# A two-layer transformer, two batches interleaved: attention units opened earlier, a closing chain moved, and turns put into the value bank

## What was changed

- The first 19 units (EARLY: one group of first scores, maxima, their turning) of an odd batch's attention are run inside the last units of the even batch's attention before it, one for one, from the unit at which that one has no first scores left; the odd attention then begins at its 20th unit.
- The closing of a mixture (turn of the summed experts, residual, layer norm, store; six units) is a generator of its own. That of the even batch runs beside the first six units of the odd batch's mixture, and the next stages wait for less of it.
- The turn of a group's value sums goes into bank A2, which held them, at unit 1 of the next group, and the division to unit 3; each attention gets four units more. The freed bank B7 serves the second scores of the first and third attention, which have three and two banks in place of two and one.
- The tables of the orders (PACE) are new for all four pairings.

```diff
+TURN_AT, NORM_AT, TURNS = 1, 3, 4
+L0_UNITS = LEAD + GROUPS * SLOTS + TURNS
+EARLY = SLOTS
...
+MOE_TAIL = LN_UNITS + 1
+LEAD_FROM = 2 * PRELUDE + 4 + GROUPS * SLOTS
...
 PACE = {
-    ("l0_odd", "ffn"): (0.8721, [(27, 0.980), (38, 1.067), (38, 1.000), (7, 0.997)],
-        [(10, 1.000), (32, 1.148), (99, 1.000)]),
+    ("l0_odd", "ffn"): (0.8922, [(8, 1.231), (20, 1.375), (40, 1.000), (20, 1.141), (2, 0.812), (5, 1.010)],
+        [(1, 0.959), (9, 0.648), (124, 1.000), (2, 0.971), (5, 1.567)]),
...
-    ("l0", "moe"): (1.0019, [(12, 1.018), (4, 1.303), (27, 1.116), (38, 0.985), (38, 1.088), (7, 0.717)],
-        [(3, 0.906), (32, 2.327), (32, 1.000), (3, 0.643), (5, 1.000)]),
+    ("l0", "moe"): (0.9290, [(12, 0.963), (4, 1.000), (27, 1.279), (20, 1.771), (20, 2.152), (20, 0.761), (20, 1.000), (2, 0.676), (5, 0.815)],
+        [(3, 0.543), (16, 1.000), (16, 1.148), (16, 1.000), (16, 0.866), (3, 0.996), (5, 1.000)]),
 }
...
+def with_lead(even, lead):
+    for u, _ in enumerate(even):
+        if LEAD_FROM <= u < LEAD_FROM + EARLY:
+            next(lead)
+        yield
...
+    alone("l0", with_lead(l0((0, 0), first=True), l0((0, 1), first=True, lead=True)))
     with eng.Fori(0, pairs) as p:
...
+        side_by_side("gla", gla((p, 1)), "moe", experts, begun, kept=MOE_TAIL)
         with eng.If(p < pairs - 1):
-            side_by_side("l0", l0((0, 2)), "moe", moe((0, 1), refill=True))
-    alone("moe", moe((pairs - 1, 1)))
+            experts = whole_moe((0, 1), refill=True)
+            begun = begin_beside(moe_tail((0, 0)), experts, MOE_TAIL)
+            side_by_side("l0", with_lead(l0((0, 2)), l0((0, 3), lead=True)), "moe", experts, begun)
+    experts = whole_moe((pairs - 1, 1))
+    begun = begin_beside(moe_tail((pairs - 1, 0)), experts, MOE_TAIL)
+    alone("moe", experts, begun)
...
+            if batch[1] == 3:
+                return A0, n
             if batch[1] == 2:
-                return (A0, B7)[n % 2], n - 1
+                return ((A0, B7)[n % 2], n - 1) if u < LEAD - 1 else (A0, n)
...
-        def st_bank(first, j):
-            return ((A1, B6)[j % 2], j - 1) if first else (A1, j)
-        def turn_bank(first):
-            return B7 if first else A1
+        def st_bank(batch, first, j):
+            if batch[1] == 2:
+                return (A1, B7)[j % 2], j - 1
+            return ((A1, B6, B7)[j % 3], j - 2) if first else (A1, j)
+        def sum_bank(batch):
+            return B3 if batch[1] else B7
...
                 elif which == 2:
                     eng.wait_ge(s["gla_done"], counter((pair, 1))("gla_done", 1))
+                    eng.wait_ge(s["moe_var"], counter((pair, 0))("moe_var", 1))
...
-                    eng.wait_ge(s["moe_done"], counter((pair, 0))("moe_done", 1))
+                    eng.wait_ge(s["moe_mul"], counter((pair, 0))("moe_mul", EM))
...
-                            if g and not first:
-                                pe.wait_ge(s["o_norm"], at("o_norm", g))
...
                             if kt == 0 and g:
-                                pe.wait_ge(s["o_sb"], at("o_sb", g))
+                                pe.wait_ge(s["o_norm"], at("o_norm", g))
...
-                        if i == SLOTS - 1:
-                            pe.wait_ge(s["o_sb"], at("o_sb", g + 1))
-                            if g and first:
-                                pe.wait_ge(s["o_norm"], at("o_norm", g))
-                            turn_tiles(bank[turn_bank(first)], lambda t: tiles_a[:, 4 + g % 2, t * P:(t + 1) * P]).then_inc(s["o_t"], 1)
+                        if i == TURN_AT and g:
+                            pe.wait_ge(s["o_sb"], at("o_sb", g))
+                            turn_tiles(bank[A2], lambda t: tiles_a[:, 4 + (g - 1) % 2, t * P:(t + 1) * P]).then_inc(s["o_t"], 1)
...
+            def moe_tail(batch):
+                at = counter(batch)
                 pe.wait_ge(s["moe_acc"], at("moe_acc", 1))
-                turn_tiles(bank[B3], lambda t: tiles_b[:, 5, t * P:(t + 1) * P]).then_inc(s["mo_t"], 1)
+                turn_tiles(bank[sum_bank(batch)], lambda t: tiles_b[:, 5, t * P:(t + 1) * P]).then_inc(s["mo_t"], 1)
...
+def its_units(batch, lead):
+    return range(EARLY) if lead else range(EARLY if batch[1] % 2 else 0, L0_UNITS)
```

More of the change, by code:

```diff
@@ L143, in unit_order, with begin_beside @@
     return order
-def alone(name, stage):
-    units = sum(1 for _ in stage)
-    assert units == len(UNIT_TIMES[name]), (name, units, len(UNIT_TIMES[name]))
[L152 to L159, removed]
+def begin_beside(tail, stage, units):
+    for _ in range(units):
+        next(tail)
+        next(stage)
+    return units
@@ L160, in side_by_side, with alone @@
+def alone(name, stage, begun=0):
+    units = begun + sum(1 for _ in stage)
+    assert units == len(UNIT_TIMES[name]), (name, units, len(UNIT_TIMES[name]))
+def side_by_side(name_a, stage_a, name_b, stage_b, begun=0, kept=0):
+    for turn in unit_order(name_a, name_b, begun, kept):
         next(stage_a if turn == "a" else stage_b)
-    over = [(name_a, stage_a)] if keep_tail else [(name_a, stage_a), (name_b, stage_b)]
+    over = [(name_a, stage_a)] if kept else [(name_a, stage_a), (name_b, stage_b)]
@@ L162, in side_by_side @@
     for name, stage in over:
         assert next(stage, None) is None, name
-    return stage_b
-def two_by_two(eng, pairs, l0, ffn, gla, moe):
-    alone("l0", l0((0, 0), first=True))
-    with eng.Fori(0, pairs) as p:
-        tail = side_by_side("l0_odd", l0((p, 1)), "ffn", ffn((p, 0)), keep_tail=True)
-        tail = side_by_side("gla", gla((p, 0)), "ffn", ffn((p, 1)), tail, keep_tail=True)
-        side_by_side("gla", gla((p, 1)), "moe", moe((p, 0)), tail)
-        with eng.If(p < pairs - 1):
-            side_by_side("l0", l0((0, 2)), "moe", moe((0, 1), refill=True))
-    alone("moe", moe((pairs - 1, 1)))
+def with_lead(even, lead):
[3 more added lines that the diff above has]
+        yield
+    assert u + 1 == len(UNIT_TIMES["l0"]) and next(lead, None) is None
@@ new lines, in two_by_two, with whole_moe @@
+def two_by_two(eng, pairs, l0, ffn, gla, moe, moe_tail):
+    def whole_moe(batch, refill=False):
+        return itertools.chain(moe(batch, refill), moe_tail(batch))
+    alone("l0", with_lead(l0((0, 0), first=True), l0((0, 1), first=True, lead=True)))
+    with eng.Fori(0, pairs) as p:
+        first, second, experts = ffn((p, 0)), ffn((p, 1)), moe((p, 0))
+        side_by_side("l0_odd", l0((p, 1)), "ffn", first, kept=LN_UNITS)
+        begun = begin_beside(first, second, LN_UNITS)
+        side_by_side("gla", gla((p, 0)), "ffn", second, begun, kept=LN_UNITS)
+        begun = begin_beside(second, experts, LN_UNITS)
+        side_by_side("gla", gla((p, 1)), "moe", experts, begun, kept=MOE_TAIL)
+        with eng.If(p < pairs - 1):
+            experts = whole_moe((0, 1), refill=True)
[4 more added lines that the diff above has]
+    alone("moe", experts, begun)
@@ L329, in load_tokens, with l0 @@
                 sp.dma_start(x_tok[:, par], src).then_inc(s["tok_in"], 16)
-            def l0(batch, first=False):
+            def l0(batch, first=False, lead=False):
                 at, par, b = counter(batch), batch[1] % 2, number(batch)
@@ L382, in l0 @@
                     yield from waits(4)
-                else:
+                elif not lead:
                     load_tokens(at, par, b)
-                for u in range(GROUPS * SLOTS + LEAD):
+                for u in its_units(batch, lead):
                     g, i = divmod(u, SLOTS)
@@ L411, in l0 @@
                     yield
+                if lead:
+                    return
                 if par == 0:
@@ L449, in moe @@
                         load_channels(2)
-                yield from waits(tail - 1)
+                yield from waits(tail - MOE_TAIL)
+            def moe_tail(batch):
+                at, par, b = counter(batch), batch[1] % 2, number(batch)
+                yield from waits(MOE_TAIL - 1)
                 sp.wait_ge(s["moe_done"], at("moe_done", 1))
@@ L456, in moe @@
                 yield
-            two_by_two(sp, B // 2, l0, ffn, gla, moe)
+            two_by_two(sp, B // 2, l0, ffn, gla, moe, moe_tail)
         def proj_bank(i):
@@ L543, in _, with l0 @@
             pool.memset(f_q[:], 0.0).then_inc(padded, 1)
-            def l0(batch, first=False):
+            def l0(batch, first=False, lead=False):
                 at, par = counter(batch), batch[1] % 2
+                if lead:
+                    yield from waits(EARLY)
+                    return
                 pool.wait_ge(s["tok_in"], at("tok_in", 16))
@@ L571, in moe, with moe_tail @@
             def moe(batch, refill=False):
-                yield from waits(len(UNIT_TIMES["moe"]))
-            two_by_two(pool, B // 2, l0, ffn, gla, moe)
+                yield from waits(len(UNIT_TIMES["moe"]) - MOE_TAIL)
+            def moe_tail(batch):
+                yield from waits(MOE_TAIL)
+            two_by_two(pool, B // 2, l0, ffn, gla, moe, moe_tail)
```

(61 more changed lines are left out.)

18 lines of the change are left out of this document (10 added, 8 removed), and 2 rows, old and new, of the table PACE.

## What the kernel has to compute

```python
x = layernorm(x + L0_attn(x))  # 16 heads of 8, rms-normed q and k, softmax over 512 keys
x = layernorm(x + L0_ffn(x))   # 8 causal heads; of 8 value and 8 output experts a gate picks one per token and head
x = layernorm(x + L1_attn(x))  # gated linear attention with a scan along the tokens
x = layernorm(x + L1_ffn(x))   # mixture of 8 experts, 128 -> 512 -> 128, the best 2 weighted
...
attn = softmax(einsum('bqhd,bkhd->bhqk', q, k) * scale)            # L0_attn
h = relu(einsum('bsd,edh->ebsh', x, W1) + b1[:, None, None, :])    # L1_ffn
out = einsum('bse,ebsd->bsd', routed, einsum('ebsh,ehd->ebsd', h, W2) + b2[:, None, None, :])
```

## Baseline

| what | before |
|---|---|
| time, median of 3 | 1257.35 us (1256.41 to 1259.36) |
| profiled execution: own time / span | 1254.14 us / 1252.4 us |
| TensorE busy / mean granted clock | 1103.7 us (88%) / 0.952 |
| VectorE, ScalarE busy | 744.2 us (59%), 517.5 us (41%) |
| row maxima (L1305), 256 of them | 168.9 us, 684 ns each |
| exponentials of attention (L993), 256 | 149.7 us, 596 ns each |
| chain that ended last, by engine | PE 75%, DVE 10%, issue 6%, ACT 5%, DMA 3% |

### Its profile

One profiled execution on the slowest core, in us unless ns is written; L12 is line 12 of the kernel. 1 busy time (PEld: TensorE's weight loads), 2 busy tenths in 40 slices (PEclk: granted clock), 3 DMA queues, 4 the chain that ended last, 5 costly groups with the idle time before them and its releaser, 6 DMA issues.

```text
span 1252.4 us, 17158 instructions
## 1 busy us (share of the span) xinstructions
PE 1103.7 (88%) x4696; PEld 536.9 (43%) x4696; DVE 744.2 (59%) x1759; ACT 517.5 (41%) x1069; POOL 29.5 (2%) x31
## 2 busy tenths in 40 slices
PE   3886999998989989977879869999979999899797
PEld 1122434543356644643323333354433665456442
DVE  4863966535687656756754258664439866476512
ACT  3264246552324415224356531656440443242243
POOL 2000000000000000000000000000001000000000
PEclk8698999998999999997999979999999999899898
DMA  3514000000010010004200140000000100100000
GB/s 108 173 61 159 2 2 3 2 2 0 1 68 2 2 68 1 1 18 117 79 21 1 50 160 2 2 1 2 2 1 16 53 1 1 68 1 1 11 1 9
DMA packets 18818, 39.73 MB, mean 32 GB/s; under 512 B 3430, under 2 KB 15462, under 8 KB 17110
## 3 DMA queue, kind: packets, MB, share of 16 engines
q1 hardware_dynamic: 18716, 38.51, 9.8%
HBM read 30.91 MB, written 7.59 MB: 31 GB/s over the span
## 4 chain that ended last, share of the span: by engine, by line
PE 75%; DVE 10%; issue 6%; ACT 5%; DMA 3%; DVEq 0%; SPq 0%; ACTq 0%
PE bank L583 69%; DVE m_tok L1305 3%; PE bank L770 3%; PE bank L588 3%; ACT probs_a L993 2%; DMA experts<-w_in 1%; DVE vals L1385 1%; DMA k_scr<-probs_a 1%; DVE x_tok L1238 1%; DMA region<-k_scr 1%; DVE tiles_b L1431 1%; ACT tiles_a L997 0%; ACT f_q L1029 0%; DVE tiles_b L1643 0%; ACT tiles_b L1161 0%
## 5 line engine op out<-in xcount | busy, mean ns | idle before, releaser
L583 PE MATMUL bank<-region 128*128 128x128 f32 (+3 forms) x1120 | 258.6, 337 | 49.1 <-ACT probs_a L993 14.7
L1305 DVE TENSOR_REDUCE m_tok<-bank 128x1 f32<-128x512 f32 x256 | 168.9, 684 | 92.2 <-PE bank L583 91.5
L583 PEld LDWEIGHTS bank<-region 128*128 128x128 f32 (+2 forms) x1120 | 124.2, 149 | 228.8 <-DVE m_tok L1305 72.4
L993 ACT ACTIVATE probs_a<-bank 128x512 f32<-128x512 f32 x256 | 149.7, 596 | 171.4 <-PE bank L583 170.7
L1154 ACT ACTIVATE probs_b<-bank,b1c 128x512 f32<-128x512 f32 x128 | 88.0, 688 | 144.6 <-PE bank L583 144.6
L1431 DVE TENSOR_TENSOR tiles_b<-bank,tiles_b 128x512 f32<-128x512 f32 x128 | 88.3, 690 | 94.1 <-PE bank L583 93.5
L583 PE MATMUL bank<-probs_b,experts 128*128 128x512 f32 x256 | 133.7, 604 | 8.8 <-DMA region<-k_scr 6.7
L583 PE MATMUL bank<-tiles_b,experts 128*128 128x512 f32 x256 | 136.4, 614 | 0.1
L583 PE MATMUL bank<-x_chan,experts 128*128 128x512 f32 x256 | 136.1, 615 | 0.0
L583 PE MATMUL bank<-experts,x_chan 128*128 128x512 f32 x256 | 123.0, 604 | 2.0 <-DVE vals L1385 1.5
L1064 ACT ACTIVATE p_ring<-p_ring,f_negmax 128x128 f32<-128x128 f32 (+3 forms) x128 | 71.5, 559 | 81.8 <-DVE f_negmax L1404 80.9
(11 more groups left out here) (214 smaller groups left out, 1131.2 us busy)
## 6 DMA issues: line engine op xcount, KB each, us to landing
experts<-w_in SPq DMA_DIRECT2D x4, 2048.0 KB, 8.0
experts<-ve_in SPq DMA_DIRECT2D x2, 2048.0 KB, 7.7
experts<-oe_in SPq DMA_DIRECT2D x2, 2048.0 KB, 12.4
region<-q_scr SPq DMA_DIRECT2D x4, 864.0 KB
region<-k_scr SPq DMA_DIRECT2D x4, 864.0 KB
k_scr<-probs_a SPq DMA_DIRECT2D x6, 384.0 KB, 4.2
k_scr<-p_ring SPq DMA_DIRECT2D x6, 384.0 KB, 12.6
region<-q_scr SPq DMA_DIRECT2D x4, 288.0 KB
```

The source lines that it names most:

```text
L583: return pe.matmul(o, lhsT=l, rhs=r, start=start, stop=stop, skip_group_check=True)
L993: act.activation(probs_a[:, j % RING_A, :], bank[st_bank(first, j)[0]][:], ACT.Exp).then_inc(s["st_exp"], 1)
L1305: dve.tensor_reduce(m_tok[:, n:n + 1], bank[s_bank(batch, first, u, n)[0]][:], AX.X, ALU.max).then_inc(s["s_max"], 1)
```

## Forecast, written ahead of the run

The prediction took TensorE to bound the kernel; early units -8, turns and banks -9, closing -6 and costs +4 summed to -19 us, giving 1238 us, with 1218 to 1254 us in 8 of 10 cases.

## On the chip

The kernel now needs 1.3% less time.

The changed kernel takes 1241.24 us (median of 4, 1236.18 to 1243.65), the kernel before 1256.88 us beside it; the ratio is 0.9869, 95% interval 0.9841 to 0.9897. The prediction was 1238 us, 1218 to 1254. The profiled execution took 1243.65 us, the longest of the four, so its gain of 10.5 us of span (1252.4 to 1241.9) is smaller than the 15.6 us of the medians.

A forecast was written before the change was run, and what follows sets the result against it.

The forecast's parts named there:

- The bound: Whole kernel: TensorE bounds it, busy for 1103.7 of 1252.4 us.
- Early units: Odd attention's opening beside feed-forward: score matmuls, 12.4 us, move into the even attention's looser trail; 8 us gained.
- Turns and banks: Attention: more second-score banks and later turns take about half of 22 us of TensorE waits (probs_a, tiles_a); 9 us gained.
- Closing: Mixture closings: three of four get the next mixture's opening beside them, against 9.9 us of waits for tiles_b; 6 us gained.
- Orders: New unit orders: whether better or worse spaced could not be read; no time assigned, left to the range.
- Costs: Four more units per attention, and second pair's prelude starting only after the even mixture's variance; 4 us lost.
- The way to lose: Third attention's one-bank early scores wait 0.7 us each, new orders open holes; 7 us lost, 1264 us; slower 0.08.

## Looking back

### Why the time was about right and the reasons were not

The kernel went from 1256.88 to 1241.24 us (0.9869), 15.6 us against the 19 us forecast. The main cause, in numbers: the closing of the even mixture, moved behind its stage, together with the new order of linear attention beside mixture, shortens those two stages from 91.3 to 83.7 us each, 15.2 us. Put on the kernel before alone, these two parts give 84.0 and 83.7 us there, but only 0.9959 in all, because the next attention beside a mixture grows from 163.3 to 173.0 us. All the rest of the change, without these two, gives 0.9960. Together they give more than the sum: the attention beside the mixture, with the new turns, banks and order and with the early units, takes 163.5 us and so holds the gain.

- **The bound.** It was said that TensorE bounds the kernel. It is busy 1103.9 us after and 1103.7 before, so all of the gain is idle time, as forecast.
- **Early units, 8 us forecast.** The step was that 12.4 us of score matmuls leave a full stretch, the odd attention beside the feed-forward, and that the trail of the attention before swallows most of them. In the changed kernel they are worth twice as much: taken out, it takes 1257.7 us, or 1260.7 with the new order kept beside the feed-forward. The stages they leave are 14.8 and 13.1 us shorter with them, far more than the 6.2 us of matmuls that each loses. The stages with the trails are 7.6 and 9.4 us longer, so the matmuls are not swallowed (of the 7.6 us a part is clock, 0.78 against 0.83; the 9.4 us came at 0.94 against 0.95). And with the old turns the same units cost: 1270.6 us against 1253.4. There the third attention's stage grew by only 4.6 us, and the stages that the units leave became 4.6 and 7.5 us longer in place of shorter. The step that failed is to price the units by the matmuls that they move: what they did to the rest of the stage they left was larger, and of either sign. The Trainium skill, "Perfetto Trace Analysis", section "Optimization Strategy", says that interleaving stretches that are limited by different engines may improve performance; here the same interleaving was a loss of 1.4% (0.9959 to 1.0098) with the old turns and a gain of 1.3% (1.0000 to 0.9869) with the new turns and banks.
- **Turns and banks, 9 us forecast.** The two waits were read rightly: of 22.2 us of waits for exponentials and copied sums 3.9 are left. But the size was off both ways. Taken out of the changed kernel they cost 29 us (1270.4 us); without the early units they and the orders of the attention that go with them are worth nothing (1.0000 with them, 0.9959 without, with the closing moved in both), since the attention beside the feed-forward then takes 203.5 and 212.1 us in place of 193.1 and 200.6, and eats what they win where attention stands beside the mixture (173.0 to 154.1, of which 8.5 us are TensorE's own time, at a granted clock of 0.95 in place of 0.92). One cost was put at nothing: in the third attention bank B7 was not freed by the moved turns but taken from its first scores, which alternated between it and A0. The waits for their maxima in that stage rose from 2.2 to 10.8 us, and to 6.4 us when the early units were taken out. The runs without the new turns did not give that bank back, so of the 29 us the 12.4 us that lie in this stage overstate what the turns are worth. The Trainium skill, "Perfetto Trace Analysis", section "Matmuls", says that independent matmuls should rotate through banks so that one result is taken out while the next is made; the trace agrees on the wait (17.0 to 2.3 us), and the runs show that the wait alone was not the time.
- **Closing, 6 us forecast.** The direction was right, the size and the mechanism were not. The step took the wait for the summed experts (9.9 us, half of it gone) as what can be won, and counted three of the four closings where only the two of the even batches move. What was won is larger, 7.6 us in each of two stages: expert matmuls now fill linear attention's closing chain (14 records behind its first turn in place of 4), so that TensorE idles 2.0 us in such a stage in place of 7.8, and the copy that ends linear attention no longer stands behind the mixture's norm in ScalarE's order. That hold was 1.7 us in the kernel before; with the new order but the closing in its old place it was 5.5 us, and these stages took 91.9 us.
- **Orders, nothing forecast.** The prediction left them to the range. With the old tables of linear attention the changed kernel takes 1252.9 us: 12 us, nearly all of it in the stages with the mixture (91.7 and 91.1 us). The table without the moved closing gives nothing as well (91.9 us).
- **Costs, 4 us forecast, for four units more in each attention and a later start of the second pair.** The last mixture, which now holds the even closing beside its opening, took 2.9 us more; that was not in the sum. The stage behind the first moved closing grew by 9.7 us with the old turns and banks, of which 2.2 us are the wait for the summed experts that moved there and the rest other waits and a lower clock; with the new ones it grew by 1.3 us (162.2 with the closing back, 163.5). No run has the four units alone.
- **The way to lose.** It was named as early scores with one bank that wait for their maxima, with ill-spaced orders: 1264 us. That wait came (2.2 to 10.8 us where the third attention runs, 4.4 us of it with the early units), and with the old turns a loss came too, 1270 us, but most of it in the stages beside the feed-forward and with either order there.

So the sum -8 - 9 - 6 + 4 came near by luck: taken out one at a time, the early units, the turns and banks, the closing with its table and the two tables cost 16, 29, 12 and 12 us, 69 us for a gain of 16 (the last two share a table).

What stays open is why the early units shorten the attention beside the feed-forward with the new turns and lengthen it with the old. The added banks can't be the reason there, for the odd attention has one bank for its second scores in every one of these kernels; that leaves the later turns and divisions and what the stage before hands over, and no run has them alone. Open, too, is why the new turns without the early units lengthen that stage by 10 us: its waits for row maxima rise from 2.4 us to 5.6 and 7.8, and in the second pair 5.4 of 11.5 us are TensorE's own matmuls at a lower granted clock (0.93 against 0.95).

### What to carry to other kernels

When every engine runs through one fixed order, price a stage by what ends it, and look at which instructions stand ahead of that one in each engine's order: here a norm of another stage held the last copy for 1.7 us, and for 5.5 us once the work before it was ordered better. Moving work out of the way pays only if the order is then set anew so that matmuls fill the freed chain; try the move and the order together, and each alone, before crediting either. Work moved out of a stage changes more there than its own time: measure the stage that it leaves as well as the one that takes it in. And when an experiment puts a part back, see that it puts back every bank that the part took.

### What the runs showed of the hardware that was not expected

The first attention has the same code before and in the run with the closing alone, and its trail took 39.06 us in one profile and 47.39 in the other. The busy times of that trail, before and in the run with the closing alone:

```profile
78.00:117.06 39.06, 24.97 (x138) 7.53 (x134) 12.25 (x35) 20.93 (x39) 0.00 (x0) 0.98 0.49 159
78.00:125.39 47.39, 34.12 (x144) 9.43 (x143) 13.74 (x37) 21.60 (x40) 1.26 (x1) 0.71 0.41 132
```

Before, TensorE was busy 24.97 us there at a granted clock of 0.98; here 34.12 us at 0.71. Two lines of TensorE's timeline in the same run show the two levels of 2.4 and 1.2 GHz, for the same eight value matmuls:

```profile
93.66 1.05 PE L610 MATMUL bank<-probs_a,vaug 128*16 128x512 f32 x8 [0.96 <-ACT probs_a L1023]
...
99.27 1.91 PE L610 MATMUL bank<-probs_a,vaug 128*16 128x512 f32 x8
```

Between them TensorE idled 0.80 us and 0.47 us, and from 78 us on it had stood still again and again for 0.2 to 1.0 us; from about 97 us to the end of the trail it stayed at the low level. So 8.3 us of one stage, half of the gain of this change, came with the clock in a stretch of short waits, and a single profile of that stage can't price 5 us. The times of whole kernels above are medians of 4 to 10 executions; the times of stages are from one profile each, and those on which the account rests came at granted clocks within 0.03 of each other, except in the first stage.
